# Preparing weights inside earlier loops, norms of two blocks first, and a last loop in pairs

## What was changed

- Gate stage: the five parts of the shared expert's weights are loaded, copied to hi (ScalarE) and subtracted to lo (VectorE) between the blocks of the gate's loop. The loop is written out, and its normalized rows go through a ring of four blocks. The block of the shared stage that did this is gone.
- Routed experts: the time mix's weights are prepared on VectorE in blocks 3 to 11, two steps a block, and the ternary weights from block 13 to 30, one piece of 512 columns a block, loaded on the sync queue.
- Time mix: mean, variance and scale of the first two blocks are made first; the rest follows after the first block's rows have been started.
- Channel mix: the ring of hidden parts has four slots instead of eight, and one buffer lies over the time mix's weights.
- Ternary: the loop goes over pairs of hidden tiles (operations of 1024 columns on ScalarE and VectorE), three of four squares move to ScalarE, the sums of squares move from GpSimd to VectorE, and rows are double-buffered.

```diff
+                def load_part(k):
+                    if k >= 2:
+                        sp.wait_ge(s_wlo, k - 1)
+                    sp.dma_start(raw[:, k % 2], parts[k][2]).then_inc(s_raw[k % 2], 16)
+                load_part(0)
+                load_part(1)
+                sp.dma_start(shared.b13[:, :], a["b13"][E * P:(E + 1) * P, :]).then_inc(s_bias, 16)
+                sp.dma_start(shared.b2[:, 0], a["b_out"][E * P:(E + 1) * P, :]).then_inc(s_bias, 16)
+                for i in range(NB):
                     sp.wait_ge(s_xn, BT * (i + 1))
-                    sp.dma_start(xn_rows[ds(i * BLK, BLK), :].rearrange("(t p) d -> p t d", p=P), xn[:, ds(BT * i, BT)]).then_inc(s_keep, 16)
-                sp.wait_ge(s_keep, 16 * NB)
+                    sp.dma_start(xn_rows[i * BLK:(i + 1) * BLK, :].rearrange("(t p) d -> p t d", p=P), xn[:, i % XR]).then_inc(s_keep[i % XR], 16)
+                    if 2 <= i < len(parts):
+                        load_part(i)
...
+                def part_high(k):
+                    act.wait_ge(s_raw[k % 2], 16 * (k // 2 + 1))
+                    act.activation(parts[k][0], raw[:, k % 2], ACT.Copy).then_inc(s_whi, 1)
+                for i in range(NB):
+                    rows(i, i % 2, i < 2)
+                    if 1 <= i <= len(parts):
+                        part_high(i - 1)
...
+                def part_low(k):
+                    dve.wait_ge(s_whi, k + 1)
+                    dve.tensor_tensor(parts[k][1], raw[:, k % 2], parts[k][0].bitcast(F32), ALU.subtract).then_inc(s_wlo, 1)
+                for i in range(NB - 2):
                     rows_low(i + 1)
                     rows(i + 2)
                     scores(i)
+                    if i < len(parts):
+                        part_low(i)
...
-        with nc.sbuf_tensor("raw_s", [P, KT * 4 * P], F32) as raw, nc.Block() as block:
-
-            chunks = [(u.w13_hi[:, j].rearrange("p k c -> p (k c)"), u.w13_lo[:, j].rearrange("p k c -> p (k c)"),
-                       a["w13"][(E * NJ + j) * P:(E * NJ + j + 1) * P, :]) for j in range(NJ)]
-            chunks.append((u.w2_hi[:].rearrange("p j d -> p (j d)"), u.w2_lo[:].rearrange("p j d -> p (j d)"), a["w2"][E * P:(E + 1) * P, :]))
-
-            @block.sync
-            def _(sp):
-                sp.dma_start(b13[:, :], a["b13"][E * P:(E + 1) * P, :]).then_inc(s_ld, 16)
-                sp.dma_start(b2[:, 0], a["b_out"][E * P:(E + 1) * P, :]).then_inc(s_ld, 16)
-                for j, (_, _, src) in enumerate(chunks):
-                    if j:
-                        sp.wait_ge(s.c13, j)
-                    sp.wait_ge(s_ld, 16 * (j + 2))
-                    sp.dma_start(raw[:, :], src).then_inc(s_ld, 16)
-
-            @block.scalar
-            def _(act):
-                for j, (hi, _, _) in enumerate(chunks):
-                    act.wait_ge(s_ld, 48 + 16 * j)
-                    act.activation(hi, raw[:, :], ACT.Copy).then_inc(s_hi, 1)
-
-            @block.vector
-            def _(dve):
-                for j, (hi, lo, _) in enumerate(chunks):
-                    dve.wait_ge(s_hi, j + 1)
-                    dve.tensor_tensor(lo, raw[:, :], hi.bitcast(F32), ALU.subtract).then_inc(s.c13 if j < NJ else s.c2, 1)
...
+class MixPreparation:
+    FIRST = 3
+    LOADS = 3
+    STEPS = 2 * KT * MixWeights.KV + 2 + KT + 1
+    BODIES = (STEPS + 1) // 2
...
+    def step(self, dve, n):
+        mix, weights = self.mix, 2 * KT * self.mix.KV
+        if n == 0:
+            dve.wait_ge(self.loaded, 16 * self.LOADS)
+            dve.tensor_scalar(mix.one_m[:], mix.vecs[:, :, 0:mix.KV], -1.0, 1.0, ALU.mult, ALU.add).then_inc(self.done, 1)
+        elif n <= weights:
+            k, v, shifted = (n - 1) // (2 * mix.KV), (n - 1) // 2 % mix.KV, (n - 1) % 2
+            dve.wait_ge(self.done, 1)
+            factor = mix.one_m[:, k, v:v + 1] if shifted else mix.vecs[:, k, v:v + 1]
+            dve.tensor_scalar(mix.w_f[:, k, shifted, v], self.w_raw[:, k, v], factor, None, ALU.mult).then_inc(self.done, 1)
+        elif n == weights + 1:
+            dve.wait_ge(self.exp_ready, 1)
+            dve.tensor_scalar(mix.decay[:, :], mix.decay[:, :], -1.0, None, ALU.mult).then_inc(self.done, 1)
+        elif n <= weights + 1 + KT:
+            m = n - weights - 2
+            dve.wait_ge(self.done, weights + 2)
+            dve.tensor_copy(mix.steps[:, m], mix.decay[:, m:m + 1].unsqueeze(2).to_broadcast([P, BI, S + 1])).then_inc(self.done, 1)
+        else:
+            dve.wait_ge(self.done, weights + 2 + KT)
+            dve.memset(mix.steps[:, :, :, 0:1], mix.NO_STATE).then_inc(self.done, 1)
...
+class TernaryPreparation:
+    FIRST = MixPreparation.FIRST + MixPreparation.BODIES + 1
+    RING = 3
+    W = 512
+    PIECES = KT * TernaryWeights.NH * P // W
+    TOTALS = 2 * PIECES
+    STEPS = 4 * PIECES + 2
...
+        if q < 2 * self.PIECES:
+            dve.tensor_reduce(self.abs_sum[:, k, j:j + 1], raw, AX.X, ALU.add, apply_absolute_value=True).then_inc(self.used, 1)
+            return
+        dst = (self.tern.up, self.tern.down)[k][:].rearrange("p a b -> p (a b)")[:, self.W * j:self.W * (j + 1)]
+        dve.wait_ge(self.limited, 3)
+        if q > 2 * self.PIECES:
+            dve.wait_ge(self.used, q)
+        dve.tensor_scalar(self.below[:, :], raw, self.limits[:, 1, k:k + 1], None, ALU.is_lt).then_inc(self.compared, 1)
+        dve.wait_ge(self.compared, q - 2 * self.PIECES + 1)
+        dve.scalar_tensor_tensor(out=dst, in0=raw, scalar=self.limits[:, 0, k:k + 1], in1=self.below[:, :], op0=ALU.is_gt, op1=ALU.subtract).then_inc(self.used, 1)
...
+                    if mixing.FIRST <= n < mixing.FIRST + mixing.BODIES:
+                        for m in range(2 * (n - mixing.FIRST), min(2 * (n - mixing.FIRST) + 2, mixing.STEPS)):
+                            mixing.step(dve, m)
+                    if ternary.FIRST <= n < ternary.FIRST + ternary.STEPS:
+                        ternary.step(dve, n - ternary.FIRST)
...
+                for i in range(EARLY):
+                    dve.wait_ge(s_got[i], 16)
+                    h_stats.block(dve, chip.h, chip.mv, i)
+                dve.wait_ge(h_stats.done, h_stats.PER * EARLY + 1)
+                norms(0)
...
+                for i in range(EARLY, NB):
+                    dve.wait_ge(s_got[i], 16)
+                    h_stats.block(dve, chip.h, chip.mv, i)
+                h_stats.finish(dve)
+                norms(1)
...
-                for n, raw in enumerate((up_raw, down_raw)):
-                    dve.tensor_reduce(abs_sum[:, n:n + 1], raw[:], AX.XY, ALU.add, apply_absolute_value=True).then_inc(s_pd, 1)
...
-                for k, (raw, dst) in enumerate(((up_raw, w_up), (down_raw, w_down))):
-                    flat = raw[:].rearrange("p a b -> p (a b)")
-                    dve.wait_ge(s_pd, n)
-                    dve.tensor_scalar(above[:, :], flat, limits[:, 0, k:k + 1], None, ALU.is_gt).then_inc(s_pd, 1)
-                    dve.tensor_scalar(below[:, :], flat, limits[:, 1, k:k + 1], None, ALU.is_lt).then_inc(s_pd, 1)
-                    dve.wait_ge(s_pd, n + 2)
-                    dve.tensor_tensor(dst[:].rearrange("p a b -> p (a b)"), above[:, :], below[:, :], ALU.subtract).then_inc(s_pd, 1)
-                    n += 3
...
+                def gelus(i, q, first):
                     if not first:
-                        act.wait_ge(s_dn[j], i)
-                    act.activation(hid_hi[:, j], act_out[:, j % RING], ACT.Copy).then_inc(s_hh, 1)
+                        act.wait_ge(s_hl, NPR * (i - 1) + q + 1)
+                    if q == 1 and not first:
+                        act.wait_ge(s_sqd, i)
+                    for j in range(2):
+                        act.wait_ge(s_up, NH * i + 2 * q + j + 1)
+                        act.activation(act_out[:, q, j], p_u[j][:, :], ACT.Gelu).then_inc(s_ge, 1)
...
+                def square(i, q, first):
+                    if not first:
+                        act.wait_ge(s_ac, (NPR - 1) * (i - 1) + max(q, 1))
+                    act.activation(squares[:, q], act_out[:, q], ACT.Square).then_inc(s_sqa, 1)
...
-            @block.gpsimd
-            def _(pool):
-                def body(i, first=False):
-
-                    for j in range(1, NH):
-                        pool.wait_ge(s_sq, NH * i + j + 1)
-                        if j == 1:
-                            if not first:
-                                pool.wait_ge(s_ss, i)
-                            pool.tensor_tensor(acc[:, :], squares[:, 0], squares[:, 1], ALU.add).then_inc(s_ac, 1)
-                        else:
-                            pool.wait_ge(s_ac, (NH - 1) * i + j - 1)
-                            pool.tensor_tensor(acc[:, :], acc[:, :], squares[:, j % RING], ALU.add).then_inc(s_ac, 1)
...
+                def add_squares(i, q, parity, early=False):
+                    if q == 1:
+                        if not early:
+                            dve.wait_ge(s_ss, i - 1)
```

(153 more changed lines are left out.)

397 lines of the change are left out of this document (191 added, 206 removed).

## The program it belongs to

```
h = wavelet(x, ...)
h = h + attention(layernorm(h), ...)            # circular binding in Fourier space
h = h + moe(layernorm(h), ...)                  # shared expert + best 2 of 8 experts
h = h + time_and_channel_mix(layernorm(h), ...) # scan over time, then squared-relu MLP
h = h + ternary_mlp(layernorm(h), w_up, w_down)

def swiglu(x):
    g = jnp.minimum(x[..., ::2], 7.0); l = jnp.clip(x[..., 1::2], -7.0, 7.0)
    return g * jax.nn.sigmoid(1.702 * g) * (l + 1.0)
shared = swiglu((xt @ sw1 + sb1) * (xt @ sw3 + sb3)) @ sw2 + sb2

xk = xa * time_mix_k + xx * (1 - time_mix_k)    # the same for v and r; xx is xa shifted by a row
k = jnp.einsum('btc,oc->bto', xk, att_Wk)

def _ternary_linear(x, w):
    alpha = jnp.mean(jnp.abs(w))
    w_t = jnp.sign(w) * (jnp.abs(w) > 0.5 * alpha)
    rms = jnp.sqrt(jnp.mean(x * x, axis=-1, keepdims=True))
    return jnp.einsum('bsd,fd->bsf', x / (rms + 1e-8), w_t)
ternary_mlp = _ternary_linear(gelu(_ternary_linear(x, w_up)), w_down)   # 256 -> 1024 -> 256
```

## The kernel as it stood

| what | value |
|---|---|
| time, median of 3 | 2121.44 us (2121.07 to 2121.5) |
| profiled execution, its own time | 2118.92 us |
| its span | 2117.1 us |
| PE busy | 1604.7 us (76%) |
| DVE busy | 1540.1 us (73%) |
| ACT busy | 994.9 us (47%) |
| POOL busy | 472.1 us (22%) |
| mean granted TensorE clock | 0.905 of full speed |
| DVE subtract of 128x1024 (w_lo_s) | 1.23 us |
| ACT copy of 128x1024 (w_hi_s) | 1.06 us |
| ACT gelu of 128x512 (act_out) | 598 ns |
| ACT table load | 1283 ns |
| PE, step from one 256-column matmul to the next in the routed loop | 0.117 us |
| PE, step from one 512-column matmul to the next in the shared loop at full clock | 0.235 us |

### Profiler output for the unedited kernel

The page is one execution under the profiler, slowest core; times in us unless marked ns, Lnnn a source line. Parts: engine busy times, 40 slices in busy tenths (PEclk is TensorE's granted clock), DMA queues, the critical chain, the costliest instruction groups (busy, mean ns, idle before and its releaser), DMA issues. The chain is left out here.

```text
span 2117.1 us, 30204 instructions
## 1 busy us (share of the span) xinstructions
PE 1604.7 (76%) x9728; PEld 1347.8 (64%) x9728; DVE 1540.1 (73%) x3007; ACT 994.9 (47%) x1677; POOL 472.1 (22%) x355
## 2 busy tenths in 40 slices
PE   0037776452999969999999999369993889966776
PEld 0023444452888869999999999334552677855665
DVE  8945999663787747777777767468996577757887
ACT  0018887122444324444444444248883555433554
POOL 0200000002730013334333342200000333212553
PEclk9997888555999989999999999779997899987998
DMA  4242443212565573435452434400001000010001
GB/s 141 89 159 87 149 150 124 86 47 77 120 184 157 157 297 105 121 68 168 124 141 51 114 82 137 112 11 0 0 0 45 1 1 0 0 41 1 21 21 39
DMA packets 102257, 181.53 MB, mean 86 GB/s; under 512 B 27184, under 2 KB 81200, under 8 KB 97536
## 3 DMA queue, kind: packets, MB, share of 16 engines
q1 hardware_dynamic: 85120, 159.59, 22.9%
q0 software_dynamic: 17024, 20.53, 5.6%
HBM read 267.31 MB, written 70.14 MB: 159 GB/s over the span
## 5 line engine op out<-in xcount | busy, mean ns | idle before, releaser
L110 PE MATMUL p_r<-xs_hi,w_r 128*128 128x256 f32 x1248 | 355.0, 284 | 1.4 <-DVE xs_lo L1603 1.4
L112 PE MATMUL p_r<-xs_hi,w_r 128*128 128x256 f32 x1248 | 351.6, 282 | 0.0
L111 PE MATMUL p_r<-xs_lo,w_r 128*128 128x256 f32 x1248 | 351.5, 282 | 0.0
L110 PEld LDWEIGHTS p_r<-xs_hi,w_r 128*128 128x128 f32 x1248 | 235.5, 189 | 1.8 <-DVE xs_lo L1603 1.8
L111 PEld LDWEIGHTS p_r<-xs_lo,w_r 128*128 128x128 f32 x1248 | 235.7, 189 | 0.0
L112 PEld LDWEIGHTS p_r<-xs_hi,w_r 128*128 128x128 f32 x1248 | 235.4, 189 | 0.0
L1481 POOL DMA_INDIRECT h_acc<-y_out,slot_token x78 | 127.8, 1639 | 357.1 <-ACT y_out L1565 293.4
L1577 ACT ACTIVATE lin_r<-p_r,b 128x256 f32<-128x256 f32 x312 | 130.0, 467 | 148.6 <-issue 128.5
L1832 PE MATMUL p_j<-xa,wm_f 128*128 128x512 f32 (+1 forms) x384 | 170.7, 603 | 0.9 <-ACT gate L1916 0.9
L1630 DVE SCALAR_TENSOR_TENSOR g_r<-p_r,b,lin_r 128x256 f32<-128x256 f32 x156 | 68.3, 479 | 107.4 <-ACT lin_r L1577 107.4
L110 PE MATMUL p_s<-x_hi,w_hi_s 128*128 (+1 forms) x256 | 102.8, 402 | 43.9 <-PEq L1253 43.9
(11 more groups left out here) (389 smaller groups left out, 4760.1 us busy)
## 6 DMA issues: line engine op xcount, KB each, us to landing
w_r<-w_split SPq DMA_DIRECT2D x78, 2048.0 KB
w_r<-w_split SPq DMA_DIRECT2D x39, 1024.0 KB
w_split<-chunk_a SPq DMA_DIRECT2D x16, 1024.0 KB, 5.0
w_split<-chunk_s SPq DMA_DIRECT2D x16, 1024.0 KB, 5.1
chunk_a<-in_w SPq DMA_DIRECT2D x16, 512.0 KB, 3.7
chunk_s<-in_w SPq DMA_DIRECT2D x16, 512.0 KB, 3.7
b<-in_b_out SPq DMA_DIRECT2D x39, 128.0 KB
h<-in_x SPq DMA_DIRECT2D x4, 1024.0 KB, 6.9
```

What stands on the lines that cost most here:

```text
L110: pe.matmul(out, w_hi, m_hi, start=(first and k == 0), stop=False)
L111: pe.matmul(out, w_hi, m_lo, start=False, stop=False)
L112: mm = pe.matmul(out, w_lo, m_hi, start=False, stop=(last and k == n - 1))
```

## Forecast, written ahead of the run

The change was taken to act at three preparation seams and in the last loop, set by VectorE; TensorE is full in routed blocks. 2121 - 31 - 20 - 24 - 28 + 5 = 2023 us, 8 in 10 between 1998 and 2047.

## On the chip

Faster: a run takes 4.9% less time than it did.

The changed kernel takes 2018.38 us (median of 4, 2017.3 to 2018.61) against 2121.47 us (4 runs, 2121.07 to 2123.15). The ratio is 0.9514, 95% interval [0.9499, 0.9529], so 103 us are gone. The profiled execution took 2018.23 us, with a span of 2016.4 us. The forecast was 2023 us.

What follows compares the result with a forecast made beforehand.

Steps and rivals of the forecast that it cites:

- The seam of the shared weights: Between routing's end and TensorE's first shared matmul: parts made beside the gate leave about 2 us of barrier, 31 us gone.
- The 3 us allowed for the gate's loop: Gate loop: it has room for making the shared weights' parts, yet 3 us of added time were allowed.
- The seam of the time mix: 1340 to 1400 us, TensorE mostly idle: with weights ready and two blocks' statistics enough, first transposes some 20 us sooner.
- The seam of the ternary weights: Where VectorE sums and compares ternary weights: about 24 us go; square root, scale and first rows stay.
- The last loop: Ternary loop of pairs: blocks of about 22.5 us, set by VectorE, fall to 19 us, 28 us gone.
- the 19: Last loop, us per block after the change: three evenly loaded engines would not overlap fully.
- TensorE's term: Last loop after the change: TensorE's work counted at 16 us a block.
- The moved work: Routed blocks: at most 1.3 us of VectorE added per 14.5 us block with 4 us slack; 2 us allowed, table loads included.
- The sum: Whole kernel: 2121 - 31 - 20 - 24 - 28 + 5 = 2023 us.
- The rival: Square table loads cost 62 us, 27 delayed routed blocks 32, the loop's 28 us gain is lost: 2140 us; slower 0.02.

## Afterwards

### Why the prediction was right

**The main cause.** The changed kernel is 103 us faster because TensorE no longer idles while weights and norms are prepared between stages, 74 us, and because VectorE no longer sets the last loop, 28 us. TensorE's busy time is the same to 0.3 us. The largest piece is the 32.4 us ahead of the shared expert's loop. With that preparation alone put back in its old place the kernel took 2051.0 instead of 2018.4 us. For the weights of the time mix and of the ternary stage no run put the preparation alone back; what they brought is read from the gaps.

**The seam of the shared weights.** The claim was that five rounds of load, copy and subtract in series held TensorE for 33 us, of which a barrier of 2 would stay: 31 us. The gap went from 33.8 to 1.4 us, 32.4. The 3 us allowed for the gate's loop were not needed: it took 74.1 us against 75.0, and routing ended at the same time with the parts in the loop and without them.

**The seam of the time mix.** The claim was 20 us, with six blocks of statistics running under the first projections. The gap went from 48.0 to 27.8 us, 20.2, and nothing was given back in the stage (226.8 against 226.7 us), although it now holds those statistics. With all eight blocks' statistics first again the kernel took 2029.7 us, 11.3 more: the order carries over half of the gain, the prepared weights the rest.

**The seam of the ternary weights.** 24 us were claimed. The gap went from 31.9 to 10.2 us, so 21.7. What stays is the end of the channel mix on VectorE, a barrier, a table load of 1283 ns, the square root and the first rows. This term was sized 2 us too high.

**The last loop.** The claim was that VectorE set it, its operations drawn out beside GpSimd's additions, and that 28 us would go. The loop went from 187.4 to 159.0 us, 28.4. The block lengths of the forecast, 22.5 and 19 us, were right too: in the middle of the loop the first up-projections of two blocks start 22.7 us apart before and 18.8 after. The working behind the 19 was partly off. It counted 15 us of VectorE, 16 of ScalarE and 16 of TensorE a block, and 3 us because engines so even would not overlap fully. VectorE's operations come to 14.5 us and ScalarE's to 15.9 (busy times of the loop, divided by eight). But TensorE needs nearly the whole block: its 96 products of 512 or 256 columns alone are 15.0 us at the steps of 0.235 and 0.117 us, the 16 products with ones 1.8 at 0.112 us, the eight transposes 0.9, and it is busy 19.25 of 20 us. That is 17.7 us; 16 is about what is left without the products with ones. So TensorE's term was over 1.5 us too small, the 3 us for imperfect overlap were too large, and that the two met at 19 us was partly luck.

That the hold-up is what made the old loop slow was shown by the old loop, put back on prepared weights, with six of seven of GpSimd's additions cut from 512 columns to one: all waits on semaphores stayed (VectorE waited 25.3 us for GpSimd's in both), squares went from 949 to 698 ns, the subtractions of the hidden lo parts (hid_lo) from 883 to 683, and the time from 2049.0 to 2012.8 us. The Trainium skill, page SBUF — State Buffer, section "Who interferes with whom", says that a VectorE instruction with two SBUF inputs contends with a GpSimd instruction that reads SBUF, and that one then waits for the other in full. The traces agree: 1.77 us instead of 0.68 beside an addition for operations with two SBUF inputs, while the subtraction that reads one input from PSUM kept its 0.68. Where additions came due amid a row of VectorE's operations, GpSimd waited instead (4.18 us for two additions of 1.29). The section also says that tensor_scalar can contend, in a mode in which it uses two ports. The update of rms, a tensor_scalar with one input, was indeed held up (1118 ns in the mean before, 164 after); in which mode it ran no trace shows.

What took the hold-ups out of the new loop is known in part. With pairs and the new order, but squares on VectorE and additions on GpSimd as before, the kernel took 2025.3 us, so pairs, order and the second buffer brought 24 of the 31 us between the old loop on prepared weights (2049.0 us) and the changed kernel. With only the additions moved back to GpSimd it took 2023.0 us, and only the update of rms was held up.

**The moved work.** 5 us were allowed for the gate and the routed blocks; the two stages together changed by -0.2 us. In a routed block the 1.2 us of an added step take the place of a wait of VectorE for ScalarE, 1.63 us long without the step and 0.45 with it. The sum said 98 us less. In the two profiled executions the seams gave 0.7 us less than claimed, the loop 0.4 more, the allowances with their 0.2 us were unspent by 5.2, and the other stretches took back 2.2, most of it ahead of the gate, in code that the change does not touch: 100.7 us. The medians lie 103.1 apart, as the profiled execution of the kernel before was 2.5 us under its median.

**The rival.** The slower outcome, 2140 us, needed a pair of table loads at each square on ScalarE and 1.2 us of delay in 27 routed blocks. Neither happened. ScalarE loads tables twice a block in the last loop, as before, at gelu and at the root. The Trainium skill, page ScalarE: Activation LUTs, section "Table sets: the hidden batching unit", says that cheap functions stand in every table set; it does not list the square among its examples, and this trace shows the 24 squares without a load of their own.

### What to carry to other kernels

Preparation that stands between two stages can be cut into steps and given to an engine that waits in an earlier loop. Here it cost nothing to speak of, with steps of 1.2 us that were shorter than that engine's wait of 1.63 us before its next operation on TensorE's path: read that wait from the timeline, not from the busy share. Norms or statistics that a stage needs block by block should be made for the blocks that the pipeline starts with, the rest behind them. And where VectorE seems full beside a busy GpSimd, compare the mean duration of the same form of operation elsewhere in the kernel before giving it less to do: 949 against 683 ns said here that over a quarter of the squares' time was spent waiting for the other engine.

### What the runs showed of the hardware that was not expected

- The old loop, freed of the hold-ups by leaving most of the additions out, is faster than the new one: 152.3 against 159.0 us from first transposes to last output matmul, 2012.8 against 2018.4 us. One difference is in plain sight. The new loop keeps its sum of squares in two halves and multiplies both by ones; in its trace, TensorE's timeline from 1880 to 1882 us shows 16 such instructions in a row where the old loop has 8:

```profile
1880.32 1.84 PE L2656 MATMUL p_s<-ones,squares_sum 128*128 128x1 f32 x16
```

  An instruction of a single column, with weights of its own, thus takes about 0.112 us (the step from one start to the next), nearly as long as one of 256 columns (0.117). Eight more in each of eight blocks are 7.2 us, near the 6.7 us between the loops. This is worked out and was not tried.
- An update of four columns can be held up longest: the addition of a constant to rms (128x4) lasted 2097 ns in the mean beside GpSimd's additions of 1024 columns, and 164 ns without them.
- Nearly the same additions on GpSimd cost 36 us in one loop (seven of 512 columns a block, six of them cut to one column) and about 4.6 us in another (three of 1024, against the same on VectorE: 2022.99 and 2018.38 us), though in both GpSimd read its operands from the same memory as VectorE.
